# An attention and mixture-of-experts kernel: six of eight batches' expert results are loaded once 61 tiles have landed, and VectorE sums two of them between expert steps

### Which function is being tuned?

```python
x = _layernorm(x + attention(x))                      # x: (8, 512, 128)
h = x.reshape(4096, 128)
probs = softmax(h @ gate_w.T)                          # 14 experts
top2_p, top2_i = top_k(probs, 2)
w = top2_p / maximum(top2_p.sum(-1), 1e-10)
all_out[n, e] = gelu(h[n] @ w1[e] + b1[e]) @ w2[e] + b2[e]      # 128 -> 256 -> 128
moe = w[:, 0:1] * all_out[n, top2_i[:, 0]] + w[:, 1:2] * all_out[n, top2_i[:, 1]]
x = _layernorm(x + clip(h + moe, -100, 100).reshape(8, 512, 128))
```

### What was edited?

- SyncE waits until the first 61 tiles (`SETTLED`) have been scattered, loads the results of batches 0 to 5, and waits for all 77 tiles only ahead of the loads of batches 6 and 7. The six go to `vst` and to a new buffer `side`, which also takes in small attention buffers; the last two go over the expert weights.
- The second table is made over 28 parts (`PARTS`) and not 14, and its tiles come in a new order: first what is left, in each expert, of the tiles that the first six batches' rows reach, then the rest.
- DVE sums batches 0 and 1 by multiply-adds with the gates, clips them, adds the residual and takes their moments in expert steps 76 to 83 (`LEAD_AT`). TensorE sums batches 2 to 7, and batches 2 to 5 no longer wait for batches 6 and 7. ScalarE makes no diagonals for batches 0 and 1.
- POOL adds no rows any more; DVE does all of them. The moments, scales and offsets have a place for each batch, so that waits for their reuse fall away. ScalarE takes its last square root after batch 4, not after batch 5.

```diff
+    PARTS = 2 * E
+    SETTLED = (KNOWN * T * TOPK + E * (P - 1)) // P
     assert FULL <= (KNOWN * T * TOPK - E * (P - 1)) // P
     SCALE = 1.0 / float(D) ** 0.5
...
-        xT_sb = sb("xT_sb", [P, T])
+        PER = NQ * TOPK * D
+
+
+        side = sb("side", [P, 3 * PER])
+        part = {n: side[:, T // 2 * at:T // 2 * (at + 1)].bitcast(BF16)
+                for at, n in enumerate(("q_1", "q_2", "q_3", "k_1", "k_2", "k_3"))}
+        filler = side[:, 3 * T:5 * T].bitcast(BF16).rearrange("p (n t) -> p n t", n=2)
+        xT_sb = side[:, 5 * T:6 * T]
         xTv_sb = sb("xTv_sb", [P, T])
-        part = {n: sb(n, [P, T], BF16) for n in ("q_1", "q_2", "q_3", "k_1", "k_2", "k_3")}
-        filler = sb("filler", [P, 2, 2 * T], BF16)
 
...
         fin_st = sb("fin_st", [P, 2, NQ, 6])
 
-        fin_mv = sb("fin_mv", [P, 4, NQ, 2])
-        fin_root = sb("fin_root", [P, LEFT, NQ])
+        fin_mv = sb("fin_mv", [P, B, NQ, 2])
+        fin_root = sb("fin_root", [P, LEFT + 1, NQ])
         fin_var = sb("fin_var", [P, LEFT, NQ])
...
         TAB_STEPS = 13
         DIAG_FROM = 14
+
+
+        LEAD = 2
+        LEAD_AT = {76: (0, 0), 77: (0, 1), 78: (0, 2), 79: (1, 0), 80: (1, 1), 81: (1, 2), 82: (0, 3), 83: (1, 3)}
 
         def tile_live(j, count=NT):
...
 
-            for n in range(STEP):
-                sp.wait_ge(y_scattered[n], 16 * -(-(NT - n) // STEP))
-
-            def load_results(q, rows, loaded):
-
-                per = TOPK * len(rows)
-                sp.dma_start(fin_o[:, q, rows[0]:rows[-1] + 1, :, :].rearrange("p i k d -> p (i k) d"),
+            def load_results(q):
+                sp.dma_start(fin_o(q).rearrange("p i k d -> p (i k) d"),
                              o_dram[q * T * TOPK:(q + 1) * T * TOPK, :].rearrange("(p r) d -> p r d", p=P)
-                             [:, TOPK * rows[0]:TOPK * rows[0] + per, :]).then_inc(loaded, 16)
+                             ).then_inc(o_loaded[q], 16)
 
             def store_results(q, rows):
                 sp.dma_start(out[q].rearrange("(i p) d -> p i d", p=P)[:, rows[0]:rows[-1] + 1, :],
                              xr[:, q * T:(q + 1) * T].rearrange("p (i d) -> p i d", i=NQ)[:, rows[0]:rows[-1] + 1, :]
                              ).then_inc(out_stored, 16)
 
-            load_results(0, (0, 1), o_loaded[0])
-            load_results(0, (2, 3), o_loaded_rest)
-            for q in range(1, B):
+
+            for n in range(STEP):
+                sp.wait_ge(y_scattered[n], 16 * -(-(SETTLED - n) // STEP))
+            sp.wait_ge(S["pv_filled"], NG * B)
+            for q in range(KNOWN):
                 if q >= 2:
 
                     sp.wait_ge(o_loaded[q - 2], 16)
-                load_results(q, range(NQ), o_loaded[q])
+                load_results(q)
+
+            for n in range(STEP):
+                sp.wait_ge(y_scattered[n], 16 * -(-(NT - n) // STEP))
+            for q in range(KNOWN, B):
+                load_results(q)
             for q in range(B - LEFT):
                 sp.wait_ge(S["fin_ready"], NQ * (q + 1))
...
             put_out(OUT_FIRST, NT)
 
-            pool.wait_ge(S["xr_copied"], 16 * B)
-            def add_rows(q):
-                pool.wait_ge(S["clipped"], q + 1)
-                rows = xr[:, q * T:(q + 1) * T]
...
                 if j == DIAG_FROM:
                     act.wait_ge(S["gate_link"], 8)
-                if DIAG_FROM <= j < DIAG_FROM + B * TOPK * NQ:
-                    diagonal(j - DIAG_FROM)
-
-            act.activation(fin_root[:, 0, 0:1], k_ones[:], ACT.Sqrt)
+                if DIAG_FROM <= j < DIAG_FROM + (B - LEAD) * TOPK * NQ:
+                    diagonal(j - DIAG_FROM + LEAD * TOPK * NQ)
+
+            act.activation(fin_root[:, LEFT, 0:1], k_ones[:], ACT.Sqrt)
 
             def scale_rows(q, rows):
...
-                    act.activation(at, at, ACT.Identity, bias=fin_off[:, q % 4, n:n + 1], scale=fin_rs[:, q % 4, n:n + 1]
+                    act.activation(at, at, ACT.Identity, bias=fin_off[:, q, n:n + 1], scale=fin_rs[:, q, n:n + 1]
                                    ).then_inc(S["fin_ready"], 1)
 
             for q in range(B - LEFT):
                 act.wait_ge(S["fin_off"], 1 + [q in these for these in SPREADS].index(True))
                 scale_rows(q, range(NQ))
-                if q == B - LEFT - 1:
+                if q == B - LEFT - 2:
                     act.wait_ge(S["fin_last"], 1)
-                    act.activation(fin_root[:], fin_var[:], ACT.Sqrt).then_inc(S["fin_rooted"], 1)
+                    act.activation(fin_root[:, 0:LEFT], fin_var[:], ACT.Sqrt).then_inc(S["fin_rooted"], 1)
...
                 step(j)
 
 
+            def residual(q):
+                for n in range(NQ):
+                    pe.matmul(psum[:, q, P * n:P * n + P], ident[:], xr[:, q * T + P * n:q * T + P * n + P],
+                              start=(n == 0), stop=False, skip_group_check=True)
+
+            def weighted(q):
+                pe.wait_ge(S["diag_ready"], (q + 1 - LEAD) * TOPK * NQ)
+                pe.wait_ge(o_loaded[q], 16)
+                for n in range(NQ):
+                    for k in range(TOPK):
+                        last = pe.matmul(psum[:, q, P * n:P * n + P], diag[:, q, k, n, :], fin_o(q)[:, n, k, :],
+                                         start=False, stop=(k == TOPK - 1), skip_group_check=True)
+                last.then_inc(S["summed"], 1)
+
             pe.wait_ge(S["xr_copied"], 16 * B)
             pe.wait_ge(S["xsT_copied"], NT)
             pe.wait_ge(S["gelu_done"], NT)
-            for q in range(B):
+            for q in range(LEAD, KNOWN):
                 if q == 4:
                     pe.wait_ge(S["y_copied"], NT)
-                if q in (4, 6):
-
-                    tile = NT - 4 if q == 4 else NT - 1
-                    pe.wait_ge(y_scattered[tile % STEP], 16 * (tile // STEP + 1))
-                for n in range(NQ):
-                    pe.matmul(psum[:, q, P * n:P * n + P], ident[:], xr[:, q * T + P * n:q * T + P * n + P],
-                              start=(n == 0), stop=False, skip_group_check=True)
-            pe.wait_ge(S["diag_ready"], B * TOPK * NQ)
-            for q in range(B):
-                pe.wait_ge(o_loaded[q], 16)
-                for n in range(NQ):
-                    if (q, n) == (0, 2):
-                        pe.wait_ge(o_loaded_rest, 16)
-                    for k in range(TOPK):
-                        last = pe.matmul(psum[:, q, P * n:P * n + P], diag[:, q, k, n, :], fin_o[:, q, n, k, :],
-                                         start=False, stop=(k == TOPK - 1), skip_group_check=True)
-                last.then_inc(S["summed"], 1)
+                residual(q)
+                weighted(q)
+            for q in range(KNOWN, B):
+                residual(q)
+            for q in range(KNOWN, B):
+                weighted(q)
 
...
+                    table(dve.tensor_copy(tabs_i[:], settled))
+                    table(dve.tensor_copy(settled, tabs_i[:]))
+                    table(dve.tensor_tensor(to_do[:, 0:E], settled, done, ALU.subtract))
+                    table(dve.tensor_tensor(region[:], begins[:, 1:PARTS + 1], begins[:, 0:PARTS], ALU.subtract))
+                    table(dve.tensor_scalar(region[:], region[:], float(P), None, ALU.mult))
+                    table(dve.scalar_tensor_tensor(out=region[:], in0=jumps[:, 0, :], scalar=float(REG), in1=region[:],
+                                                   op0=ALU.mult, op1=ALU.add))
                     table(dve.tensor_tensor(rest[:], tile_no[:], done[:, 0:1], ALU.add))
 
             def second_table():
                 dve.wait_ge(drained["rk"], B)
                 dve.tensor_copy(first_free[:], nxt[0:1, :]).then_inc(S["free_known"], 1)
                 table = linker(S["tab_link"], 0)
-                tiles_of, upto, step_to = (tabs[:, n, :] for n in range(1, 4))
                 table(counts())
                 tiles(table, (P - 1.0) / P)
-                table(dve.tensor_tensor(tiles_of, tiles_of, done[:, 0:E], ALU.subtract))
-                table(dve.tensor_tensor_scan(upto, unit[:], tiles_of, 0.0, ALU.mult, ALU.add))
-                table(dve.scalar_tensor_tensor(out=step_to, in0=tiles_of, scalar=-float(P), in1=region[:],
+                table(dve.tensor_tensor(to_do[:, E:PARTS], tabs[:, 1, :], begins[:, E:PARTS], ALU.subtract))
+                table(dve.tensor_tensor_scan(upto2[:], unit[:], to_do[:], 0.0, ALU.mult, ALU.add))
+                table(dve.scalar_tensor_tensor(out=jumps[:, 1, :], in0=to_do[:], scalar=-float(P), in1=region[:],
                                                op0=ALU.mult, op1=ALU.add))
-                entries(table)
+                table(dve.tensor_scalar(passed2[:], upto2[:], tile_no[:, 0:1], None, ALU.is_le))
+                table(dve.tensor_tensor(jumped[:], jumps[:], passed2[:].unsqueeze(1).to_broadcast([P, 2, PARTS]),
+                                        ALU.mult))
```

(153 more changed lines are left out.)

1 line of the change is left out of this document (removed).

### What did one profiled run look like?

The page is one execution under the profiler, slowest core; times in us unless marked ns, Lnnn a source line. Parts: engine busy times, 40 slices in busy tenths (PEclk is TensorE's granted clock), DMA queues, the critical chain, the costliest instruction groups (busy, mean ns, idle before and its releaser), DMA issues.

```text
span 519.5 us, 20419 instructions
## 1 busy us (share of the span) xinstructions
PE 421.7 (81%) x8282; PEld 278.0 (54%) x8282; DVE 365.6 (70%) x918; ACT 326.0 (63%) x777; POOL 273.4 (53%) x435
## 2 busy tenths in 40 slices
PE   6798988989999988989999987687467867686880
PEld 2454455464454454454454553246466756686880
DVE  7985887988888878878888985528744544453085
ACT  5284866867767767767767657346366656666025
POOL 6032244366466466466466566716756566666352
PEclk9898999999999999999999999969779999899996
DMA  6546498553553553552543302131434222221474
GB/s 202 171 141 192 127 281 228 165 159 93 167 156 94 169 156 91 160 167 86 164 148 96 106 20 68 54 79 38 130 100 108 79 73 77 73 76 36 126 239 122
DMA packets 77517, 65.18 MB, mean 125 GB/s; under 512 B 12118, under 2 KB 71773, under 8 KB 77424
## 3 DMA queue, kind: packets, MB, share of 16 engines
q1 hardware_dynamic: 72480, 55.27, 36.6%
q0 software_dynamic: 4512, 8.54, 4.9%
q10 hardware_dynamic: 432, 0.07, 0.1%
HBM read 36.88 MB, written 25.46 MB: 120 GB/s over the span
## 4 chain that ended last, share of the span: by engine, by line
PE 55%; issue 16%; DVE 7%; ACT 7%; DMA 4%; another core or an unknown queue 4%; SPq 3%; POOL 2%; POOLq 0%; DVEq 0%; ACTq 0%
PE psum L972 20%; PE psum L1059 14%; PE psum L1006 9%; ACT probs L826 5%; PE psum L1215 4%; PE psum L1232 4%; DMA experts<-o_dram 3%; PE psum L1019 2%; DVE nmax L1372 2%; SPq L450 1%; PE psum L1207 1%; POOL o_dram L777 1%; ACT xr L954 1%; DVE probs L1606 1%
## 5 line engine op out<-in xcount | busy, mean ns | idle before, releaser
L826 ACT ACTIVATE probs<-psum 128x512 f32<-128x512 f32 x320 | 177.7, 597 | 88.8 <-PE psum L972 71.6
L1372 DVE TENSOR_REDUCE nmax<-psum 128x2 f32<-128x1024 f32 (+7 forms) x256 | 181.7, 746 | 35.2 <-PE psum L1019 29.9
L708 POOL TENSOR_SCALAR_AFFINE_SELECT probs<-probs 128x512 f32<-128x512 f32 x186 | 85.4, 485 | 120.1 <-ACT probs L826 119.8
L972 PE MATMUL psum<-qst,kst 128*32 128x512 bf16 (+3 forms) x2048 | 126.5, 303 | 19.7 <-issue 8.7
L1006 PE MATMUL psum<-kst,qst 128*32 128x512 bf16 (+7 forms) x2048 | 103.0, 290 | 13.2 <-issue 7.0
L777 POOL DMA_INDIRECT o_dram<-probs,xs x77 | 77.2, 1002 | 57.6 <-DVE probs L1606 32.2
L1059 PE MATMUL psum<-probs,vst 128*32 128x512 f32 (+3 forms) x1024 | 88.0, 438 | 3.6 <-issue 3.4
L1006 PEld LDWEIGHTS psum<-kst,qst 128*32 128x32 bf16 x2048 | 51.8, 97 | 52.7 <-issue 31.5
L972 PEld LDWEIGHTS psum<-qst,kst 128*32 128x32 bf16 x2048 | 43.5, 96 | 56.6 <-ACT probs L826 32.4
L1019 PE MATMUL psum<-bmask,bident 128*32 128x64 bf16 (+2 forms) x1280 | 69.6, 200 | 2.1 <-issue 1.9
L1019 PEld LDWEIGHTS psum<-bmask,bident 128*32 128x32 bf16 x1280 | 37.6, 98 | 19.3 <-issue 3.7
(11 more groups left out here) (227 smaller groups left out, 655.6 us busy)
## 6 DMA issues: line engine op xcount, KB each, us to landing
kst<-dk SPq DMA_DIRECT2D x62, 128.0 KB, 2.9
qst<-dq SPq DMA_DIRECT2D x31, 256.0 KB, 3.1
xs<-xs_dram SPq DMA_DIRECT2D x77, 66.0 KB
experts<-o_dram SPq DMA_DIRECT2D x7, 512.0 KB, 4.6
dk<-k SPq DMA_DIRECT2D x7, 384.0 KB, 3.1
dq<-q SPq DMA_DIRECT2D x7, 384.0 KB
xT_sb<-in_xT SPq DMA_DIRECT2D x8, 256.0 KB
xTv_sb<-in_xT SPq DMA_DIRECT2D x8, 256.0 KB
```

The costliest lines, as they stand in the source:

```text
L708: pool.affine_select(out=view, in_=view, compare_op=ALU.is_ge, fill=0.0, base=0, pattern=[[0, view.shape[1]], [1, P]], channel_multiplier= ...
L826: act.activation(probs[:, c % 2, p, kk * T:(kk + 1) * T], ps_t[:, k % 2, :], ACT.Exp, scale=SCALE).then_inc(S["exp_done"], 1)
L972: last = pe.matmul(out[32 * g:32 * g + 32], stationary[:, 32 * g:32 * g + 32], moving, skip_group_check=True, **flags)
L1372: last = dve.tensor_reduce(nmax[:, c, 2 * t:2 * t + 2], ps[:, :, at:at + TWO * (t + 1)], AX.X, ALU.max, negate=True)
```

### What were the times without the change?

| | us |
|---|---|
| median of 3 runs (520.53 to 522.7) | 522.23 |
| the profiled execution's own time | 521.22 |
| its span | 519.5 |
| PE busy | 421.7 (81%) |
| DVE busy | 365.6 (70%) |
| ACT busy | 326.0 (63%) |
| POOL busy | 273.4 (53%) |

### What was expected?

Transfers, then the tail behind them, were taken to bound the kernel where the change acts. 6.9 us from the earlier last sum plus about 1 from the root, minus 1 of delay, gave 7 us less: 515.2 us, range 510.5 to 520.

### Faster or slower?

The kernel now needs 1.9% less time.

The changed kernel took 513.05 us (median of 10 executions, 508.51 to 517.47); the kernel before took 521.77 us beside it (10 executions, 519.88 to 525.3). The ratio is 0.9809 with a 95% interval of 0.977 to 0.9848, about 10 us less. It leaves out disturbed executions, which the medians hold, so the medians alone give 8.7 us. On a second occasion the same kernel took 512.18 us against 522.41: ratio 0.9826 (0.9784 to 0.9867), 9.1 us less.

What follows compares the result with a forecast made beforehand.

Steps and rivals of the forecast that it cites:

- Loads and last sum before the change: Behind the last scatter's issue, eight loads took 18.9 us; TensorE summed the last batch as its load landed, ending at 507.72.
- Six loads fit beside the last 16 tiles at little cost: Six loads start near 464, where the last 16 tiles leave DMA 0.10 busy; they land by about 481.
- TensorE then sets the pace, and its last sum ends near 500.8, 6.9 us earlier: After the expert stage, TensorE, free at 482.7, needs 12 us for four batches and 6 us for what is left.
- VectorE's work between expert steps holds up the last tile by 1 us: Between expert steps, DVE gets about 9 us of added work; most fits its idle time, 1 us delays the last tile.
- The tail behind the last sum gets about 1 us shorter, as ScalarE's root comes a batch earlier: Behind the last weighted sum, ScalarE's root no longer waits behind two batches' scaling: about 1 us gained.
- The feared outcome: Expert stage: multiply-adds delay the last scatter 9 us, early loads some 8 more; about 526 us. Slower by over 0.5%: 0.05.

### Why was the prediction right, and where its terms were off?

The main cause of the gain: six of the eight result loads left the stretch behind the last scatter, where their landing set the end. With TensorE summing all eight batches and all loads behind the last tile, the kernel took 523.07 us, 1.0008 of before (0.9972 to 1.0044), with the residual rows ahead of the sums, and 1.0082 with them in between. With those sums and six loads early it took 516.25 us, 0.9866 (0.9791 to 0.9942). The changed kernel has 0.9809 and 0.9826. So with TensorE summing all eight batches the early loads are worth 1.4%, 7.4 us of 522, against the better order, and VectorE's sums of two batches add 0.4 to 0.6%, 2 to 3 us, which the intervals do not resolve. The single profiles, read from the first scatter to the end, divide it in another way: 171.1 us with all loads late, 166.7 with six early (4.4 less), 161.1 and 163.2 with VectorE's sums too (3.5 to 5.6 less again).

VectorE's sums without the early loads give nothing. With the loads of batches 2 to 5 put back behind the last tile, and everything else of the change kept, the kernel took 522.38 us, 0.9985 of before. That run holds more than the transfers: its last load landed at 505.83 and its last sum ended 6.0 us later, since TensorE had waited 11.26 us for the first late load and then did residual rows and sums in turn, 2.68 us a batch.

Step by step:

- *Loads and last sum before the change (as forecast).* Behind the last scatter eight loads took 18.9 us, one landing each 2.3 us at the end. A weighted sum takes TensorE 1.92 us, so it waited again and again, five times and 3.5 us in all, the last time for the last load.
- *Six loads fit beside the last 16 tiles at little cost (right).* They are issued from 462.80 to 473.68 while the DMA share rises from 0.10 to 0.60, and the last scatter is issued at 484.18 instead of 484.43. From the first scatter to the last it is 1.5 us longer than before (137.7 against 136.2), and kernels with the same six early loads differ by 2.7 us there (136.4 to 139.1). TensorE waits for none of the six, nor for the last two, which are issued at 486.55. Those were forecast to land near 494 and landed at 490.01 and 491.54; this did not matter, as TensorE came to them at 492.91.
- *TensorE then sets the pace, and its last sum ends near 500.8, 6.9 us earlier (mechanism right, size too small).* It ended at 496.65, 11.1 us earlier. Two terms were mis-sized. First, TensorE was taken as free at 482.7. That was where the timeline had been cut: the row that opens it there is the rest of a longer one. Read without the cut, residual rows began at 480.73 before the change, and they begin at 480.40 after it, worth 2.3 us. The row of before in full, and four of the changed kernel:

```profile
480.73 5.41 PE L1288 MATMUL psum<-xr,ident 128*128 128x128 f32 x47
...
480.40 1.06 PE L1292 MATMUL psum<-xr,ident 128*128 128x128 f32 x8
481.30 1.95 PE L1300 MATMUL psum<-vst,probs 128*128 128x128 f32 x16
483.08 1.06 PE L1292 MATMUL psum<-xr,ident 128*128 128x128 f32 x8
483.98 1.95 PE L1300 MATMUL psum<-side,probs 128*128 128x128 f32 x16
```

  Second, a batch was priced at 0.94 + 2.05 = 2.99 us by adding the lengths of two rows. From one batch's residual rows to the next it is 2.68 us (480.40 to 483.08), since each row's end lies over the start of the next (480.40 + 1.06 is 481.46, the next starts at 481.30). Six batches make 1.9 us of that. 2.3 and 1.9 are the 4.2 us between forecast and profile. The Trainium skill, page "Perfetto Trace Analysis", section "Tensor Engine Instruction (MATMUL, LD_WEIGHTS)", says that a matmul's end in a profile is computed from its size, with a delay for SBUF, and not observed. The overlapping rows here (1.06 us long, the next 0.90 us behind its start) agree with that.
- *VectorE's work between expert steps holds up the last tile by 1 us (not resolved).* The last scatter was no later in the changed kernel's two profiles (484.18 and 483.64, before 484.43), but the first had come 1.7 and 2.6 us earlier. From the scatter of tile 60 to the last it was 25.0 and 24.8 us, 24.1 before, which would be the 1 us; but with all loads late and no sums on VectorE it was 25.0 and 24.1. No gain from the place between the steps was found either: with the same sums behind the last step the kernel took 513.11 us beside 512.18. VectorE clips a batch each 2.24 us when it has a backlog and TensorE delivers one each 2.68, so it catches up most of the 8.9 us that the sums take; in the profile that shows this TensorE also stood nearly still for 3 us.
- *The tail behind the last sum gets about 1 us shorter, as ScalarE's root comes a batch earlier (right).* It is 10.9 us after and 11.8 before. Before, the root started 1.95 us behind the variance that it reads (511.77 to 513.72), as ScalarE was still scaling; after, 0.41 us behind it (500.84 to 501.25). With all loads late and the root moved as well the tail is 12.1: there VectorE has a backlog and clips the last batch 1.7 us behind its sum (510.03 to 511.74), against 0.5 after the change (496.65 to 497.14).

The forecast of 7 us less stood against 10.0 and 9.1 us by the ratios (8.7 and 10.2 by the medians): a cautious sum, since both mis-sized terms made TensorE's share too long. That the median (513.05 us) lies 2.2 us from the forecast, when the last sum in the profile came 4.2 us earlier than forecast, is in part chance: the profiled execution, 509.31 us, is one of the fastest. The feared outcome, in which the multiply-adds and the early loads slow the expert stage by 9 and 8 us, did not come: that stage is 1.5 and 1.8 us longer. Its own figure does not follow either: the gains alone give 522.2 - 6.9 - 1 = 514.3 us, and 17 us on top of that are about 531 us, not 526.

What sets the end now can be read from the chain of waits of the changed kernel (start us, us, what):

```profile
480.57 0.89 PE psum L1292 x8
481.46 1.79 PE psum L1300 x16
483.25 0.89 PE psum L1292 x8
...
493.07 1.80 PE psum L1300 x16
...
495.50 0.86 DVE fin_st L1758 x4
496.37 0.29 DVE fin_mv L1761 x4
...
497.72 1.66 POOL fin_rs L818
...
499.70 1.65 ACT xr L967 x4
501.35 0.10 ACT fin_root L975
501.45 1.54 ACT xr L967 x4
```

No DMA stands in it up to the stores. It runs through TensorE without a gap from 480.57, leaves it at the sum of batch 6, whose clip VectorE does ahead of batch 5's moments, and goes over POOL's power for the scale (1.66 us) to ScalarE's scaling.

What stays open is the exact worth of VectorE's two sums. The traces give TensorE 19.3 us without them and 12.5 to 14.2 with them, 5 to 7 us more, the timed ratios only 2 to 3 us, and their intervals overlap (0.9791 to 0.9942 against 0.9784 to 0.9867). That their work between steps takes part of it back would fit, but with the sums put behind the last step the kernel was no faster (513.11 us beside 512.18). The runs do not take apart the smaller pieces of the change either (the new tile order, all additions on VectorE, a place for each batch's moments, the root); with all loads late and TensorE summing all, they gave nothing together (1.0008).

### What carries over to other kernels?

Where a late stage waits for all of an earlier one, ask which of its inputs are settled sooner, and order the earlier stage so that most are: here 61 of 77 tiles settle six of eight batches, and their loads go into a stretch in which the DMA engines were 0.10 busy. Once the transfers are gone, price the next limit by the distance from one row's start to the next row's of the same kind, not by adding row lengths, and widen the window until the first row of a stretch is whole. The order of matmuls that is harmless when the inputs are there (residual rows between sums) cost 0.7% when all loads came late (1.0082 against 1.0008): work that could be done ahead of the first landing was left for behind it.

### What did the runs show of the hardware beyond that?

In the repeat of the changed kernel TensorE stalled inside one batch, mostly between matmuls of a group that it had already begun, and for nothing that the profile shows (timeline):

```profile
482.54 0.40 PE L1292 MATMUL psum<-xr,ident 128*128 128x128 f32 x2 [0.33 <-issue]
483.99 0.39 PE L1300 MATMUL psum<-side,probs 128*128 128x128 f32 x2 [1.05 <-issue]
484.70 0.27 PE L1300 MATMUL psum<-side,probs 128*128 128x128 f32 x1 [0.32 <-issue]
485.42 1.70 PE L1300 MATMUL psum<-side,probs 128*128 128x128 f32 x13 [0.45 <-issue]
```

Single matmuls stand about 0.7 us apart there. The last sum ended at 497.84, 19.1 us behind the first residual row (478.70), where the first profile had 16.25. The kernel with the sums behind the steps shows the same near 484 to 488 us and took 19.5 us for the six batches; the first profile of the changed kernel has no such gap. The cause was not looked for. About 3 us of a 513 us kernel come and go with it, which may be part of the spread from 508.51 to 517.47.

A wait also costs clock. In the kernel in which TensorE idled 9.95 us ahead of its first sum, the granted clock was 1.00 from 482 to 486 us, 0.50 from 490 to 498 (1.2 of 2.4 GHz) and 1.00 again from 502 on, and the first 16 matmul records took 3.75 us instead of 1.95. Where it idled 11.26 us it was 0.50 from 490 to 498 too, and they took 3.60 us. Where the longest wait was 2.18 us, the clock of the whole stretch from 482 to 503 us was 1.00.

The stretch of the last 16 tiles (466 to 482 us), in which the early loads run, had a granted clock of 0.89 in both profiles of the changed kernel and in the one with TensorE summing all batches, but 1.00 in the one with VectorE's sums behind the steps, 1.00 before and 1.00 and 0.98 with all loads late. Whether the early loads have a part in it is not shown.
